# Group norm, dynamic 3x3 convolution and residual: ScalarE's squares and VectorE's strip maxima in another order

**Profiler page.** The page is one execution under the profiler, slowest core; times in us unless marked ns, Lnnn a source line. Parts: engine busy times, 40 slices in busy tenths (PEclk is TensorE's granted clock), DMA queues, the critical chain, the costliest instruction groups (busy, mean ns, idle before and its releaser), DMA issues.

```text
span 726.7 us, 14467 instructions
## 1 busy us (share of the span) xinstructions
PE 644.5 (89%) x5794; PEld 265.5 (37%) x5794; DVE 684.9 (94%) x582; ACT 575.2 (79%) x702; POOL 573.7 (79%) x421
## 2 busy tenths in 40 slices
PE   1798999999999999999999998899998899999994
PEld 0333333343333334333333333333333333343341
DVE  6799999999999999999999999899899999899955
ACT  5877888888888888888888887788788788688730
POOL 6889888988888898888888977778877788788700
PEclk9999999999999999999999999999999999999998
DMA  9999999999999999999999999999999999999978
GB/s 355 422 422 429 429 425 429 430 422 434 426 431 430 428 431 428 431 429 428 430 431 429 429 425 432 431 430 428 428 430 430 431 427 430 414 417 350 408 311 305
DMA packets 25794, 303.51 MB, mean 418 GB/s; under 512 B 2624, under 2 KB 7552, under 8 KB 8448
## 3 DMA queue, kind: packets, MB, share of 16 engines
q1 hardware_dynamic: 25584, 302.46, 98.5%
q10 hardware_dynamic: 144, 0.13, 0.1%
HBM read 151.59 MB, written 150.99 MB: 416 GB/s over the span
## 4 chain that ended last, share of the span: by engine, by line
DVE 49%; DMA 31%; issue 6%; PE 5%; DVEq 0%; ACT 0%
DVE x_sb L499 28%; DVE strip_max L461 19%; DMA x_sb<-x_in 15%; DMA x_out<-x_sb 15%; PE c_ps L611 2%; PE ab_ps L588 1%; PE ab_ps L599 1%; DVE tapsel L487 1%; PE ab_ps L571 1%; DVE tapw L492 1%; DVE fbias L482 0%; DVE ref L472 0%; DVEq L70 0%; PE c_ps L618 0%; PE c_ps L627 0%
## 5 line engine op out<-in xcount | busy, mean ns | idle before, releaser
L499 DVE SCALAR_TENSOR_TENSOR x_sb<-c_ps,zbias,x_sb 128x1536 f32<-128x1536 f32 x190 | 342.1, 1800 | 10.7 <-PE c_ps L611 10.7
L461 DVE TENSOR_REDUCE strip_max<-x_sb 128x3 f32<-128x1536 f32 x192 | 332.4, 1735 | 0.2 <-DMA x_sb<-x_in 0.2
L306 POOL TENSOR_TENSOR sums<-sums,x_sb 128x1152 f32<-128x1152 f32 x120 | 317.2, 2643 | 13.2 <-POOL sums L306 0.4
L373 ACT ACTIVATE squares<-x_sb,ref 128x2304 bf16<-128x2304 f32 x128 | 282.6, 2208 | 45.5 <-DVE ref L472 26.6
L611 PE MATMUL c_ps<-fields,tapw 32*128 32x384 f32 x1520 | 182.7, 533 | 15.4 <-DVE x_sb L499 11.3
L306 POOL TENSOR_TENSOR sums<-x_sb 128x1152 f32<-128x1152 f32 x60 | 159.7, 2662 | 35.5 <-DMA x_sb<-x_in 35.5
L571 PE MATMUL ab_ps<-x_sb,w_fold 128*32 128x480 f32 (+2 forms) x1536 | 157.6, 536 | 4.1 <-ACT fields L409 1.2
L397 ACT ACTIVATE f_sb<-ab_ps,fbias 128x480 f32<-128x480 f32 (+1 forms) x192 | 119.6, 634 | 50.3 <-PE ab_ps L571 44.8
L588 PE MATMUL ab_ps<-f_sb,stw 128*32 128x392 f32 x1152 | 145.5, 514 | 1.3 <-ACT f_sb L397 1.3
L599 PE MATMUL ab_ps<-s_sb,const_sb 32*128 32x384 f32 x1152 | 137.6, 487 | 1.7 <-ACT s_sb L404 0.6
L611 PEld LDWEIGHTS c_ps<-fields,tapw 32*128 32x128 f32 x1520 | 65.5, 183 | 85.4 <-DVE x_sb L499 79.7
(11 more groups left out here) (52 smaller groups left out, 241.1 us busy)
## 6 DMA issues: line engine op xcount, KB each, us to landing
x_out<-x_sb SPq DMA_DIRECT2D x61, 2304.0 KB, 22.4
x_sb<-x_in SPq DMA_DIRECT2D x50, 2304.0 KB, 27.6
x_sb<-x_in SPq DMA_DIRECT2D x24, 1152.0 KB, 22.3
x_out<-x_sb SPq DMA_DIRECT2D x9, 768.0 KB, 5.5
x_sb<-x_in SPq DMA_DIRECT2D x6, 768.0 KB, 8.7
const_sb<-const_in SPq DMA_DIRECT2D x1, 352.5 KB, 10.6
const_sb<-const_in ACTq DMA_DIRECT2D x1, 128.0 KB, 5.3
w_sb<-w_in SPq DMA_DIRECT2D x1, 64.0 KB, 10.7
```

Source lines behind the costliest of these rows:

```text
L306: nc.gpsimd.tensor_tensor(to, quarter(h, 0) if j == 1 else to, quarter(h, j), ALU.add).then_inc(summed, 1)
L373: nc.scalar.activation(squares[:], half(h)[:, j * QPIX:(j + 1) * QPIX], ACT.Square, bias=ref[:, m % NX:m % NX + 1], scale=-1.0, accum_out= ...
L461: nc.vector.tensor_reduce(strip_max[:, p, :], blocks, AX.XY, ALU.max).then_inc(maxed, 1)
L499: nc.vector.scalar_tensor_tensor(part, c_banks(h, g)[:, :, 0:GPIX], zbias[:], part, ALU.add, ALU.add).then_inc(c_added, 1)
```

**Timings so far.**

- median of 3 runs: 728.55 us (728.47 to 728.58)
- the profiled execution: its time, its span: 728.5 us, 726.7 us
- busy share PE, DVE, ACT, POOL: 89%, 94%, 79%, 79%
- DMA: 303.51 MB, mean 418 GB/s
- mean granted TensorE clock: 0.986
- adds (L499): 190 with 1800 ns each, 342.1 us
- strip maxima (L461): 192 with 1735 ns each, 332.4 us
- squares (L373): 128 with 2208 ns each, 282.6 us
- totals (L388): 60 with 1155 ns each, 69.3 us
- chain that ended last: DVE 49%, DMA 31%, issue 6%, PE 5%

**Computes.**

```python
# x: (32, 128, 96, 96) float32; Cm = 32
def _gn(v, G=32, eps=1e-5):
    g = v.reshape(B_, G, C_ // G, H_, W_)
    m = mean(g, axis=(2, 3, 4)); s = var(g, axis=(2, 3, 4))
    return ((g - m) / sqrt(s + eps)).reshape(v.shape)

def _L0_conv_ref(x, w1, b1, wk, bk, b_adap, w_fuse, b_fuse):      # K = 3, PAD = 1
    f = relu(_conv1x1(x, w1, b1))                                 # 128 -> 32 channels
    pooled = x.reshape(N, C, 3, H // 3, 3, W // 3).max(axis=(3, 5))
    g = relu(_conv1x1(pooled, w1, b1))
    W_dyn = wk * g + bk                                           # (N, Cm, Cm, 3, 3) from outer broadcast
    y = conv(f, W_dyn, padding 1, one group per image) + b_adap
    return _conv1x1(y, w_fuse, b_fuse)                            # 32 -> 128 channels

out = x + _L0_conv_ref(_gn(x), ...)
```

**Modification.** On ScalarE the order of a step was f, square 0, s, total (even steps), square 1, fields; it becomes f, total (even steps), s, square 0, fields, square 1. The total of odd steps stays ahead of f. On VectorE, where the strip maxima of half t+3 stood as strips 0, 1 and 2 behind the three adds of step t, now strip 2 of half t+2 stands behind the first add, with the reduction of an image's strips behind it, and strips 0 and 1 of half t+3 behind the second and third. The work itself is the same.

```diff
--- before.py
+++ after.py
@@ -423,14 +423,14 @@
                 if ahead and t % HALVES == 1:
                     total(t + AHEAD - 1)
                 take_f(t)
+                if ahead and t % HALVES == 0:
+                    total(t + AHEAD - 1)
+                take_st(t)
                 if t + AHEAD < STEPS:
                     square(t + AHEAD, 0)
-                take_st(t)
-                if ahead and t % HALVES == 0:
-                    total(t + AHEAD - 1)
+                take_fields(t)
                 if t + AHEAD < STEPS:
                     square(t + AHEAD, 1)
-                take_fields(t)
 
         @block.vector
         def _(dve):
@@ -499,11 +499,13 @@
                 nc.vector.scalar_tensor_tensor(part, c_banks(h, g)[:, :, 0:GPIX], zbias[:], part, ALU.add,
                                                ALU.add).then_inc(c_added, 1)
 
+
             def strips(t, j):
-                if t + AHEAD < STEPS:
-                    strip_maximum(t + AHEAD, j)
-                    if j == 2 and (t + AHEAD) % HALVES == 1:
-                        pool_maxima((t + AHEAD) // HALVES)
+                h, s = (t + AHEAD, j - 1) if j > 0 else (t + AHEAD - 1, 2)
+                if AHEAD < h < STEPS:
+                    strip_maximum(h, s)
+                    if s == 2 and h % HALVES == 1:
+                        pool_maxima(h // HALVES)
 
             take_ref(0)
             for h in range(HALVES):
```

**After the run.** The kernel needs nearly the same time, 0.17% more.

The changed kernel takes 730.1 us (729.11 to 730.77, 15 runs) and the kernel before 728.7 us (728.47 to 729.35, 15 runs). The ratio is 1.0017, with a 95% interval of 1.0011 to 1.0024: slower by about 1.2 us by that ratio and by 1.4 us by the medians, where 757 us was predicted. It is less than 0.2%, yet clear of the noise.

What follows compares the result with a forecast made beforehand. The prediction took VectorE and transfers as the limits, with a loop through ScalarE's f having little more time. The loop's net 1.5 us in two steps adds 45 us over 30 pairs: 728.5 + 45 - 16 = about 757 us, range 742 to 776.

Steps and rivals of the forecast that it cites:

- The later f: On ScalarE, f was to begin 0.8 us later in even steps and 2.1 us in odd: 2.9 us in two steps.
- What is given back between f and project: Some 0.3 us in two steps: project's wait behind the product was to fall into the later f.
- What is given back behind squares: Fields of even steps and s of odd steps would no longer wait for a square: 1.1 us back.
- The transfers: At the slower pace transfers ask for less, so most of VectorE's roughly 15 us idle after 400 us goes: minus 16.
- The maxima: On VectorE, strip maxima one add later were to remove waits, no work; the sum gave them no term.
- Which loop: The loop to lengthen was fields, TensorE's unit a, ScalarE's f, project, s, spread, fields: net 1.5 us in two steps.

**Why the prediction was wrong.**

The prediction said 757 us (742 to 776) and slower; the kernel takes 730.1 us against 728.7 us, slower by 1.4 us by the medians and by 1.2 us by the ratio. The direction is right, the size is not. The main cause of the measured outcome: the new order makes two steps 0.34 us longer (21.53 instead of 21.19 us), and the transfers, which already run at 429 GB/s and hold the kernel before up from about 440 us to 640 us, hide nearly all of it: the changed kernel, which is late anyway, is held up only from about 585 us on. With the stores cut to three quarters of their bytes, the kernel before takes 715.7 us and the changed one 726.4 us: without that limit the change costs 10.7 us, with it 1.4 us.

- **The later f.** The prediction said that f would begin 0.8 us later in even steps and 2.1 us later in odd ones, 2.9 us together. Measured, f begins 3.22 instead of 2.47 us after the fields in the even step and 4.38 instead of 2.31 in the odd one: 0.75 and 2.07 us later. Right.
- **What is given back between f and project: the step that failed.** The prediction allowed 0.3 us, "a wait of project behind the product, which then falls into the later f". Measured from f's start to project's start, the trace before has 2.26 us (even) and 2.65 us (odd), the trace after 1.73 and 1.72. That gives back 1.46 us, and it has two parts. 0.84 us is the wait of project behind the product: project began 0.29 us (even) and 0.66 us (odd) after f had ended, and now begins 0.06 and 0.05 us after it. The 0.3 us cover the even step alone; in the odd step product 0 also has the statistics sum in front of it, and the wait was left out. The other 0.62 us is f itself: before, its three parts followed TensorE's units one by one, 1.97 and 1.99 us for the three, and started late it finds the units done and takes 1.67 us, while one part lasts about 0.63 us in both kernels. The idle 1.34 us of ScalarE in front of f was seen, but not that there was waiting between its parts as well. Three lines of the trace before for this, f of the odd step and project of an odd and an even step:

```profile
379.82 2.18 PE L588 MATMUL ab_ps<-f_sb,stw 128*32 128x392 f32 x18
...
390.08 2.18 PE L588 MATMUL ab_ps<-f_sb,stw 128*32 128x392 f32 x18
...
398.36 1.99 ACT L397 ACTIVATE f_sb<-ab_ps,fbias 128x480 f32<-128x480 f32 x3
```

- **What is given back behind squares.** Predicted 1.1 us (0.6 in front of the fields, 0.56 in front of s). Measured from project's start to the fields' start, 5.43 instead of 5.97 us in the even step and 5.05 instead of 5.53 in the odd one: 1.02 us. Right. With these the sum is 2.82 - 1.46 - 1.02 = 0.34 us for two steps (the three pieces make up the whole cycle, so they must add up to it), where 1.5 us was predicted; over some 30 pairs that is 10 us and not 45.
- **The transfers.** The prediction took 16 us of waits off the total, all that VectorE idled after 400 us. They went only in part: between 400 and 600 us VectorE's idle time fell from 9.6 to 3.2 us, but between 600 and 700 us it stayed, 6.2 us before and 6.1 us after:

```profile
600.00:700.00 100.00, 93.03 (x838) 38.26 (x836) 93.82 (x82) 76.49 (x95) 74.82 (x59) 0.98 0.94 390
```

```profile
600.00:700.00 100.00, 90.03 (x814) 37.55 (x818) 93.91 (x81) 74.76 (x98) 74.79 (x59) 0.98 0.93 386
```

So the term was right in kind and too large. The price of the limit was measured, with and without the shorter stores, as 13.0 us in the kernel before and about 3.7 us in the changed one: 9.3 us and not 16 are hidden. In these terms the time is 728.7 + 10.7 - 9.3 = 730.1 us, which closes by construction, as both terms are differences of the same four times. What tests the account is that the pace gives the 10.7 us: 0.34 us over some 30 pairs is 10 us.
- **The maxima.** The prediction said they remove waits and no work, and gave them nothing. With the maxima moved alone the kernel took 728.9 us beside 728.7, two steps 21.26 us. With the squares moved alone it took 728.8 us and 21.32 us. Both together make 21.53 us, more than the sum of both, since the reduction of an image's strips (0.17 us) moves out of a wait of VectorE and leaves the wait, 0.24 us in the odd step, in place.
- **Which loop.** The prediction reckoned along f, project, s and spread. The loop that closes last in the changed kernel runs from square and total of an odd step over the statistics sum and product 0 to VectorE's first add (so the chain of waits), then along VectorE to product 1 of the even step and over spread to the fields (so the waits in the timeline). The two loops are close: they share the square and the total, and in the even step spread begins 0.55 us after s has ended where in the odd step it begins 0.13 us after it, so the predicted loop is, by an estimate from these two figures, some 0.4 us shorter: about 21.1 us, no longer than the 21.19 us of before. The right direction is so in part luck, as the loop that did lengthen the steps is not the one that was named. Putting the total of odd steps behind f, which lets f start 1.2 us earlier but the total end later, made the kernel with short stores 76 us slower (802.4 against 726.4 us). That shows that the end of the total counts, but not its price, since project was late too and the mean granted clock fell from 0.994 to 0.928 in that run.

What stays open is the last microsecond. In the traces both kernels are level at the fields of step 56 (641.61 and 641.65 us), and the changed one needs 2.0 us more for the last seven steps: 0.67 us in two pairs at the new pace, 1.05 us in step 61, whose f waits for the last square, and 0.3 us in step 62; 0.3 us of it comes back in the last stores. With ScalarE's order of before restored from step 56 on, the trace has 1.4 us less there, but the kernel took 729.6 us, ratio 1.0011 (1.0001 to 1.0020), which is not told apart from the 1.0017 (1.0011 to 1.0024) of the whole change. So that the whole loss lies in the end is read from the traces and not shown by the times.

The Trainium skill, "DMA: Bandwidth & Descriptors", section "Where 436 GB/s comes from", puts the ceiling of a core's 16 ports at 435 GB/s. This case's traces agree: 429 GB/s, just under it, at a DMA share of 1.01, held for hundreds of microseconds in both kernels.

**What to carry to other kernels.**

When an operation moves later on an engine that follows another in parts, subtract what the time over its parts shrinks by and what its consumer waited for something else: measure from its start to its consumer's start, in each kind of step (here even and odd), and not only the idle time in front of it. Where transfers run at their limit, first price a change in the order of work with fewer bytes; the difference between that and the full kernel is what the limit will hide. A sum that several waits of an in-order engine depend on (here the statistics sum in front of product 0) should have its inputs ready first, even if the operation that gives them looks like spare work.

**What the runs showed of the hardware.**

With the total behind f, TensorE waited 1.81 us in an odd step for it, after a stretch with a granted clock of 1.00. Directly behind the wait the mean granted clock was 0.74 and then 0.62, between its two levels of 1.2 and 2.4 GHz, and project took 3.44 us instead of 2.18. Such waits, 30 in all with 54.5 us together, stand beside a mean granted clock of 0.928 for the whole kernel, where it was 0.994 without them. In the step shown the wait of 1.81 us was followed by 1.6 us more in the matmuls behind it: 1.30 instead of 0.93 us for the product and 3.44 instead of 2.18 us for project.

The Trainium skill, "TensorE: Matmul & The Clock Gate", section "Part 1: The HAM clock gate", says that activity releases a throttle that is on by default. This run agrees: the clock is low behind the wait (0.74, then 0.62) and full again, 1.00, behind project, when TensorE has worked without a pause as long as that wait.
